# A two-layer gated transformer block on eight cores: expert weights in 12 pieces, each issued behind another round of scores, other arrays issued later, and stages in another order

## The chip, the cores and the metric

One Trainium2 chip, one program on all 8 of its cores. Each core takes 4 of the 32 sequences (256 tokens) and does all of the work for them; the cores exchange nothing. The metric is the time on the device of the slowest core, in microseconds, the median of several runs. The time before is 144.99 us, the median of 3 runs (144.68 to 145.25).

## The reference

`x` is 32 sequences of 64 tokens with 128 features. Two layers, each an attention-like block and a feed-forward block, all four with a gated residual:

```python
x = x + tanh(g_xattn[0]) * L0_xattn(layernorm(x), ctx, ctx)   # 16 heads of 64, 128 memory slots beside the 64 keys
x = x + tanh(g_ffn[0])   * L0_ffn(layernorm(x))               # three layers of +1/-1 weights, relu between
x = x + tanh(g_xattn[1]) * L1_xattn(layernorm(x), ctx, ctx)   # a recurrence over the 64 tokens
x = x + tanh(g_ffn[1])   * L1_ffn(layernorm(x))               # 32 experts of width 64, 8 chosen per token, and a shared one
```

The recurrence, per token t: `r = decay*r + k*v; inp = (q*r) @ Wi.T + bi; gate = sigmoid(inp @ Wg.T + bg); state = tanh((gate*state + (1-gate)*inp) @ A.T + inp @ Bm.T); out = state @ Wo.T + bo`. An expert computes `(silu(x @ wg.T) * (x @ wu.T)) @ wd.T`, weighed by its routing score. Gate, up and down weights of the 32 experts are 1 MB each in float32.

## The kernel before

All arithmetic is float32. A core's tokens are cut in two halves of the sequence, h = 0 (tokens 0 to 31 of each of its 4 sequences) and h = 1 (32 to 63), 128 tokens each.

Layer 0's attention runs in 16 rounds i, one per half and pair of heads. A round is: `scores` (L811, L815: 32 small matmuls on TensorE, s_s counts the rounds that are done), `max` on VectorE (L556, a row minimum of negated scores), `exp` on ScalarE (L428), `inv` on VectorE (L560), `norm_a` and `norm_b` on GpSimd (L330), `tr_p` on TensorE (L823, transposes), `evac_t` on VectorE (L565), `out` on TensorE (L836, L841), `evac_o` on ScalarE (L437) and `proj` on TensorE (L852). The projections of keys and queries (`keys`, `queries`, L768 and L770, placed by `place_k` and `place_q`), and of values (`values`, L757, evacuated at L548 with bias bv) stand between the first rounds. After 8 rounds half 0 goes on to its residual (`res0`, L591), the feed-forward layers (`L1`, `L2`, `L3`) and the recurrence (`step`, one matmul L916, a tanh L463, one VectorE operation L650 per token), while rounds 8 to 15 fill the engines beside it. Steps in IN_TILES are issued as two matmuls of half the columns. The experts are taken in chunks of 256 hidden units: `G` and `U` (gate and up products, L942 and L952), `silu`, `up`, `weigh`, `Th` (transpose, L963), `evac_h`, `dn` (down product, L982, four matmuls). `warm` stages are transposes of an identity (L763) into an unused bank, which keep TensorE busy.

The order of the work on each compute engine is written out by hand. PE_AT, ACT_AT, DVE_AT and POOL_AT give each stage its slots in the engine's list; `run` sorts by slot and calls them. An engine works through its list in order, each instruction waits for the semaphores it needs.

SyncE (SP) issues all input transfers from one queue, in the order of L289 to L307 and without any wait: head, front, the first keys of the memory, wkq1, wv, bv, the rest of mk_t, mv, wkq2, wo, signs, bo0, l1_w, bo1, the shared arrays, route_w, and gate_w, up_w and down_w as one transfer of 1 MB each. Then it waits for each half's result and writes it out. signs holds the +1/-1 weights as bytes; they are expanded by `ffn_w` on ScalarE (L414) and GpSimd (L338). bo0 is read by `bias0` on GpSimd (L358), l1_w first by `half_a` on VectorE (L581). The first reader of the expert weights is `G` number 0, slot 175 of 277 on TensorE.

Of the kernel before, what the change touches and what calls it, by code (L numbers as in the profile page):

```python
# [57 lines left out]
REST = HD - 2 * FRONT  # L58

# [13 lines left out]
    mask=(2, 5), keys=(1, 4, 9, 15, 19, 23, 26, 31), tr_x=(3,), queries=(6, 8, 13, 16, 18, 22, 27, 37), values=(7, 12, 14, 17),  # L73
    scores=(10, 11, 20, 24, 29, 33, 36, 42, 45, 50, 58, 60, 65, 76, 82, 83), tr_p=(21, 25, 30, 34, 39, 43, 48, 51, 59, 66, 75,
    79, 86, 90, 98, 104), out=(28, 32, 35, 41, 44, 49, 52, 55, 62, 81, 84, 91, 93, 100, 102, 110), proj=(38, 40, 46, 47, 53, 54,
    56, 57, 80, 88, 95, 96, 106, 107, 108, 112), T0=(61, 117), L1=(63, 64, 120, 122), L2=(67, 68, 69, 70, 71, 72, 73, 74, 126,
    128, 130, 132, 136, 138, 140, 142), L3=(77, 78, 146, 147), T1=(85, 155), Wi=(87, 158), Wg=(89, 162), Z=(92, 167), step=(94,
    97, 99, 101, 103, 105, 109, 111, 114, 116, 119, 121, 123, 125, 127, 129, 131, 133, 135, 137, 139, 141, 143, 145, 148, 150,
    152, 154, 157, 160, 164, 168, 170, 173, 176, 178, 181, 183, 185, 187, 189, 191, 193, 195, 197, 199, 202, 204, 207, 209, 211,
    213, 215, 217, 219, 220, 222, 223, 225, 228, 230, 232, 233), ro=(166, 234), T2=(171, 237), logit=(174, 239), G=(175, 179,  # L80
    182, 186, 190, 194, 201, 206, 214, 240, 242, 245, 248, 250, 253, 256, 260, 264), U=(177, 180, 184, 188, 192, 198, 203, 210,
    241, 243, 247, 249, 251, 254, 257, 263), Th=(196, 200, 205, 208, 216, 221, 226, 231, 244, 252, 255, 259, 261, 265, 267, 269,
    272, 273), dn=(212, 218, 224, 227, 229, 235, 236, 238, 246, 258, 262, 266, 268, 270, 271, 274, 275, 276), warm=(0, 113, 115,
    118, 124, 134, 144, 149, 151, 153, 156, 159, 161, 163, 165, 169, 172))
ACT_AT = dict(
    xt0=(0,), place_q=(1, 3, 5, 8, 10, 11, 17, 26), exp=(4, 6, 7, 9, 12, 13, 14, 15, 19, 20, 23, 24, 27, 28, 30, 31, 34, 35, 39,
    41, 44, 45, 47, 49, 51, 52, 53, 54, 57, 59, 63, 65), evac_o=(16, 21, 25, 29, 32, 36, 38, 40, 48, 55, 56, 61, 66, 69, 72,
    75), gates=(2,), ffn_w=(18, 22, 33, 37, 42), xt=(43, 79), relu1=(46, 83), relu2=(50, 94), inp=(58, 101), gate=(60, 103),
    tanh=(62, 64, 67, 68, 70, 71, 73, 74, 76, 77, 78, 80, 81, 82, 84, 85, 86, 87, 88, 89, 90, 91, 92, 93, 95, 96, 97, 98, 99,
    100, 102, 104, 105, 106, 107, 109, 110, 112, 114, 115, 117, 118, 119, 121, 123, 125, 126, 127, 128, 131, 132, 135, 137, 138,  # L90
    139, 140, 143, 144, 145, 146, 149, 151, 152, 154), sig=(108, 155), silu=(111, 113, 116, 120, 122, 130, 134, 136, 147, 156,
    158, 159, 160, 161, 163, 165, 168, 170), evac_h=(124, 129, 133, 141, 142, 148, 150, 153, 157, 162, 164, 166, 167, 169, 171,
    172, 173, 174))
DVE_AT = dict(
    place_k=(0, 2, 6, 10, 13, 17, 21, 27), values=(3, 8, 11, 12), max=(4, 7, 15, 18, 23, 26, 30, 33, 36, 38, 44, 47, 48, 53, 59,
    63), inv=(9, 14, 19, 22, 25, 29, 32, 35, 39, 42, 46, 50, 54, 57, 65, 72), evac_t=(16, 20, 24, 28, 31, 34, 37, 40, 43, 51,
    52, 56, 61, 66, 70, 75), scales=(1,), out_gate=(5,), half_a=(62,), scan=(45,), res0=(41, 79), norm0=(49, 84), res1=(55, 97),
    norm1=(58, 100), ret=(60, 103), drive=(64, 106), step=(67, 68, 69, 71, 73, 74, 76, 77, 78, 80, 81, 82, 83, 85, 86, 87, 88,
    89, 90, 91, 92, 93, 94, 95, 96, 98, 99, 101, 102, 104, 105, 107, 109, 110, 113, 114, 116, 118, 119, 121, 123, 125, 128, 130,
    131, 132, 133, 135, 137, 138, 139, 141, 142, 144, 145, 146, 147, 148, 149, 150, 152, 153, 154), res2=(108, 155), norm2=(112,  # L100
    157), xf=(111, 156), rt1=(115, 159), rt2=(122, 160), rt3=(124, 161), rt4=(126, 162), rt5=(127, 164), up=(117, 120, 129, 134,
    136, 140, 143, 151, 158, 163, 165, 166, 168, 169, 170, 171, 172, 173), res3=(167, 174))
# [955 lines left out]
```

## Time and profile before

| | |
|---|---|
| median of 3 runs | 144.99 us (144.68 to 145.25) |
| the profiled execution | 146.47 us |
| its span, slowest core (core 2) | 144.9 us |
| spans of cores 0 to 7 | 142.9, 142.8, 144.9, 137.2, 139.6, 144.5, 136.7, 143.4 us |
| mean granted TensorE clock of cores 0 to 7 | 0.952, 0.928, 0.918, 0.950, 0.963, 0.929, 0.975, 0.929 |
| busy on core 2: PE, PEld, DVE, ACT, POOL | 89, 72, 52, 39, 29% of the span |
| longest wait of PE on core 2 | 4.7 us before a score matmul (L811), releaser "issue" |

The span runs from a core's first instruction to its last; the time of the execution has 1.5 us around it. PE is TensorE's matmuls and PEld its weight loads, which overlap them; DVE is VectorE, ACT ScalarE, POOL GpSimd, SP SyncE. A name such as L811 is the line of the program. In the chain of waits each entry is the work that the end of the execution hung on at that time, followed back from the last instruction; "issue" there is time in which the engine waited for nothing that the profile shows.

### The profile page before, as it was taken

The numbers are of one execution on the slowest core, as the hardware profiler recorded it, in microseconds if no ns is written. First come the engines' busy times: TensorE is split into PE (matmuls) and PEld (weight loads), VectorE is DVE, ScalarE is ACT, GpSimd is POOL, SyncE is SP. The second block draws the span as 40 slices with busy tenths as digits, with TensorE's granted clock in tenths as the row PEclk, the third lists the DMA queues.
The fourth block names the chain that finished last, engine by engine and source line by source line (L and its number), as shares of the span: only waits on it lengthen the run. The fifth ranks groups of instructions, "written<-read, shape, count | busy, mean of one in ns | idle before, by whom it ended". The sixth has DMA issues, their size and how long they took to land.

```text
span 144.9 us, 3707 instructions; the slowest of 8 cores (136.7 to 144.9 us)
## 1 busy us (share of the span) xinstructions
PE 128.8 (89%) x1370; PEld 104.2 (72%) x1370; DVE 75.1 (52%) x283; ACT 56.8 (39%) x208; POOL 42.3 (29%) x76
## 2 busy tenths in 40 slices
PE   5989999339997999699989998999899789899993
PEld 5946578138884999577878877776587578787992
DVE  2545896412657648944531134467635313379830
ACT  3023759304574634453232132333416313124650
POOL 2100547920459645243010002100412201113640
PEclk9999999965899999999999999999959955569999
DMA  3999997994000000000000000000000000000000
GB/s 70 286 226 360 300 105 118 267 344 190 5 0 5 0 5 2 5 0 0 5 0 0 0 5 2 0 0 0 2 5 0 0 0 0 0 0 7 18 0 18
DMA packets 3121, 8.50 MB, mean 59 GB/s; under 512 B 480, under 2 KB 1440, under 8 KB 2720
## 3 DMA queue, kind: packets, MB, share of 16 engines
q1 hardware_dynamic: 3104, 8.28, 21.3%
q8 instruction: 11, 0.18, 0.5%
q14 instruction: 6, 0.05, 0.1%
HBM read 8.14 MB, written 0.13 MB: 57 GB/s over the span
## 4 chain that ended last, share of the span: by engine, by line
PE 76%; DVE 9%; issue 5%; DMA 4%; ACT 2%; SPq 1%; DVEq 0%; ACTq 0%
PE bank L982 7%; PE score_banks L916 6%; PE bank L823 6%; PE bank L916 5%; DMA wv<-in_wv 4%; PE bank L770 4%; PE bank L836 4%; PE score_banks L811 4%; PE bank L852 3%; PE bank L763 3%; PE score_banks L880 3%; PE bank L952 3%; PE bank L757 3%; PE bank L942 3%; PE score_banks L952 3%
## 5 line engine op out<-in xcount | busy, mean ns | idle before, releaser
L330 POOL TENSOR_TENSOR prob<-prob,inv_sum 128x256 f32<-128x256 f32 x32 | 19.2, 615 | 33.0 <-DVE inv_sum L560 33.0
L650 DVE SCALAR_TENSOR_TENSOR gated<-gate_th,state 128x4 f32<-128x4 f32 x63 | 11.1, 176 | 31.5 <-ACT state L463 31.2
L428 ACT ACTIVATE prob<-score_banks,row_min 128x256 f32<-128x256 f32 x32 | 15.0, 471 | 8.8 <-DVE row_min L556 4.6
L391 POOL TENSOR_TENSOR hid<-gu,chosen 128x256 f32<-128x256 f32 x16 | 9.7, 614 | 28.9 <-DVE gu L709 15.3
L916 PEld LDWEIGHTS score_banks<-gated,half_a 128*128 128x128 f32 (+1 forms) x74 | 11.3, 211 | 9.4 <-DVE gated L650 8.6
L763 PE MATMUL bank<-ident 128*128 128x128 f32 x74 | 13.7, 323 | 1.8 <-POOL ident L316 1.8
L556 DVE TENSOR_REDUCE row_min<-score_banks 128x2 f32<-128x512 f32 x16 | 11.0, 684 | 7.6 <-PE score_banks L815 7.4
L916 PE MATMUL score_banks<-gated,half_a 128*128 128x4 f32 (+1 forms) x74 | 12.4, 261 | 2.7 <-DVE gated L650 2.6
L322 POOL TENSOR_TENSOR rstd<-mean_var,minus_half 128x1 f32<-128x1 f32 (+1 forms) x7 | 4.0, 575 | 33.1 <-DVE mean_var L505 33.1
L463 ACT ACTIVATE state<-score_banks 128x4 f32<-128x4 f32 x32 | 5.7, 178 | 20.2 <-PE score_banks L916 20.1
L565 DVE COPY pt<-bank 128x512 f32<-128x512 f32 x16 | 10.9, 684 | 4.3 <-PE bank L823 3.5
L463 ACT ACTIVATE state<-bank 128x4 f32<-128x4 f32 x32 | 5.7, 178 | 18.5 <-PE bank L916 17.9
L982 PE MATMUL bank<-expert,h_t 128*128 128x128 f32 x64 | 12.5, 338 | 0.0
L811 PE MATMUL score_banks<-keys,q_t 64*32 64x128 f32 x256 | 8.1, 294 | 4.7 <-issue 4.7
L916 PEld LDWEIGHTS bank<-gated,half_a 128*128 128x128 f32 (+1 forms) x80 | 8.3, 164 | 5.4 <-DVE gated L650 3.2
L916 PE MATMUL bank<-gated,half_a 128*128 128x4 f32 (+1 forms) x80 | 10.9, 238 | 1.3 <-DVE gated L650 1.3
L763 PEld LDWEIGHTS bank<-ident 128*128 128x128 f32 x74 | 10.4, 167 | 1.9 <-issue 1.8
L982 PEld LDWEIGHTS bank<-expert,h_t 128*128 128x128 f32 x64 | 11.0, 245 | 0.1
L823 PE MATMUL bank<-ident,prob 128*128 128x128 f32 x64 | 10.7, 293 | 0.0
L811 PEld LDWEIGHTS score_banks<-keys,q_t 64*32 64x32 f32 x256 | 3.3, 108 | 7.1 <-issue 6.3
L823 PEld LDWEIGHTS bank<-ident,prob 128*128 128x128 f32 x64 | 7.7, 151 | 0.8 <-POOL prob L330 0.2
L420 ACT ACTIVATE q_t<-bank,neg_q 128x256 f32<-128x256 f32 x8 | 3.8, 474 | 10.9 <-PE bank L770 8.4
(172 smaller groups left out, 254.3 us busy)
## 6 DMA issues: line engine op xcount, KB each, us to landing
expert<-in_gate_w SPq DMA_DIRECT2D x1, 1024.0 KB, 20.0
expert<-in_up_w SPq DMA_DIRECT2D x1, 1024.0 KB, 21.0
expert<-in_down_w SPq DMA_DIRECT2D x1, 1024.0 KB, 22.4
wv<-in_wv SPq DMA_DIRECT2D x1, 512.0 KB, 6.5
bv_bc<-in_bv SPq DMA_DIRECT2D x1, 512.0 KB, 9.0
mv<-in_mv SPq DMA_DIRECT2D x1, 512.0 KB, 10.0
wkq<-in_wkq SPq DMA_DIRECT2D x1, 512.0 KB, 11.1
wo<-in_wo SPq DMA_DIRECT2D x1, 512.0 KB, 12.1
```

Of the source, the lines that this page charges most:

```text
L330: nc.gpsimd.tensor_tensor(pb, pb, inv_sum[:, i % 2, q:q + 1].to_broadcast([P, 2 * P]), ALU.mult).wait_op(s_inv, i + 1, GE).then_inc(s_pn, 1)
L391: nc.gpsimd.tensor_tensor(hid[:, k % RING, :].rearrange("p (e i) -> p e i", i=I), gu[:, k % RING, :].rearrange("p (e i) -> p e i", i=I), c ...
L428: nc.scalar.activation(prob[:, i % 2, q, :], B_S[i % 2][:, q, 0:2 * P], ACT.Exp, bias=row_min[:, i % 2, q:q + 1], scale=-1.0, accum_out=ro ...
L463: nc.scalar.activation(of_step(state[:, h, :], t), of_step(B_Z[h][:, 0:TH], t), ACT.Tanh).wait_op(s_z, t + 1, GE).then_inc(s_st, 1)
L556: nc.vector.tensor_reduce(row_min[:, i % 2, :], B_S[i % 2][:, :, 0:2 * P], AX.X, ALU.min).wait_op(s_s, i + 1, GE).then_inc(s_mx, 1)
L565: nc.vector.tensor_copy(pt[:, i % 2].rearrange("p q n c -> p (q n c)"), B_T[:]).wait_op(s_t, i + 1, GE).then_inc(s_pt, 1)
L650: nc.vector.scalar_tensor_tensor(out=gated[:, t % 2, :], in0=of_step(gate_th[:, n // SH, :], n), scalar=1.0, in1=of_step(state[:, t // SH, ...
L763: nc.tensor.transpose(idle[:, 0:P], ident[:], ident[:])
L811: nc.tensor.matmul(B_S[i % 2][rows, e, 0:P], q_t[hs, j, h, b], keys[hs, 0, j, :], start=True, stop=True)
L823: mm = nc.tensor.transpose(B_T[:, P * (2 * q + n):P * (2 * q + n) + P], prob[:, i % 2, q, P * n:P * n + P], ident[:]).wait_op(s_pn, NP * i ...
L916: mm = nc.tensor.matmul(of_step(B_Z[t // SH][cs, 0:TH], t), half_a[:, 0, cs], gated[:, (t - 1) % 2, :], start=False, stop=True, skip_group ...
L982: mm = nc.tensor.matmul(B_DN[:, 0:D], h_t[:, k % RING, P * i:P * i + P], expert[:, 2, P * m:P * m + P], start=m == 0, stop=False).wait_op( ...
```

## The change

Four things. The three expert arrays are each loaded in four transfers of 256 KB (2 KB of each partition) instead of one, and SP waits for one more finished round of scores before each: the first is issued when s_s is 6, the next at 7, and so on to 16, where the last three stand. Before signs SP waits for s_s 2, before l1_w for s_s 4. The readers wait for 64 instead of 16 on an expert array's semaphore. And the four slot tables, with WARM_AT and IN_TILES, are replaced by others: the same stages (one `warm` more), in another order.

```diff
+PIECES = 4
...
                 sp.dma_start(wo[:], a["wo"]).then_inc(s_wo, 16)
+                sp.wait_ge(s_s, 2)
                 sp.dma_start(signs[:], a["signs"]).then_inc(s_signs, 16)
                 sp.dma_start(bo0[:], a["bo0"].partition_broadcast(P)).then_inc(s_bo0, 16)
+                sp.wait_ge(s_s, 4)
                 sp.dma_start(l1_w[:], a["l1_w"]).then_inc(s_l1w, 16)
...
                 for n, w in enumerate(("gate_w", "up_w", "down_w")):
-                    sp.dma_start(expert[:, n, :], a[w]).then_inc(s_we[n], 16)
+                    for c in range(PIECES):
+                        at = slice(MT * P // PIECES * c, MT * P // PIECES * c + MT * P // PIECES)
+                        sp.wait_ge(s_s, min(6 + PIECES * n + c, NH * HP))
+                        sp.dma_start(expert[:, n, at], a[w][:, at]).then_inc(s_we[n], 16)
...
-                        pe.wait_ge(s_we[0], 16)
+                        pe.wait_ge(s_we[0], 16 * PIECES)
...
-                        pe.wait_ge(s_we[1], 16)
+                        pe.wait_ge(s_we[1], 16 * PIECES)
...
-                            pe.wait_ge(s_we[2], 16)
+                            pe.wait_ge(s_we[2], 16 * PIECES)
...
-    mask=(2, 5), keys=(1, 4, 9, 15, 19, 23, 26, 31), tr_x=(3,), queries=(6, 8, 13, 16, 18, 22, 27, 37), values=(7, 12, 14, 17),
-    scores=(10, 11, 20, 24, 29, 33, 36, 42, 45, 50, 58, 60, 65, 76, 82, 83), tr_p=(21, 25, 30, 34, 39, 43, 48, 51, 59, 66, 75,
+    mask=(1, 4), keys=(3, 6, 9, 14, 19, 24, 31, 37), tr_x=(2,), queries=(5, 7, 10, 13, 17, 23, 26, 32), values=(11, 15, 16, 18),
+    scores=(8, 12, 20, 22, 28, 29, 36, 40, 44, 52, 54, 61, 62, 77, 82, 83), tr_p=(21, 25, 30, 34, 38, 42, 45, 50, 55, 64, 67,
...
-IN_TILES = (8, 12, 17, 22, 24, 25, 26, 29, 30, 31, 54, 56, 61, 62)
+IN_TILES = (8, 9, 13, 20, 23, 24, 25, 26, 29, 30, 31, 39, 49, 55, 57, 60, 62)
```

Other slots that the prediction speaks of, before and after: on PE the 64 steps end at 233 and at 235, `dn` has (212, 218, 224, 227, 229, 235, 236, 238, 246, 258, ...) and (208, 214, 219, 221, 228, 234, 238, 249, 250, 262, ...); on ScalarE the first `ffn_w` has 18 and 16; on GpSimd `ffn_w` has (16, 24, 25) and (12, 19, 23), `bias0` (10, 12) and (8, 22); on VectorE `half_a` has 62 and 39, `max` starts (4, 7, 15) and (2, 6, 14), `out_gate` has 5 and 49.

## Rows read from the trace of the kernel before

**Rows 1.** The page of core 2: the span, then line | busy us, mean ns | idle before

```profile
span 144.9 us, 3707 instructions; the slowest of 8 cores (136.7 to 144.9 us)
...
L916 PE MATMUL score_banks<-gated,half_a 128*128 128x4 f32 (+1 forms) x74 | 12.4, 261 | 2.7 <-DVE gated L650 2.6
...
L982 PE MATMUL bank<-expert,h_t 128*128 128x128 f32 x64 | 12.5, 338 | 0.0
```

**Rows 2.** Spans and mean granted clock by core

```profile
core 0: 142.9 us, clock 0.952
...
core 2: 144.9 us, clock 0.918
...
core 4: 139.6 us, clock 0.963
...
core 6: 136.7 us, clock 0.975
```

**Rows 3.** Chain of waits, core 2: start us, length us, what

```profile
26.48 4.70 issue
...
44.09 0.36 DVE head L591
```

**Rows 4.** The same chain on core 0

```profile
28.16 3.07 issue
...
44.05 0.36 DVE head L591
```

**Rows 5.** The same chain on core 4

```profile
28.98 1.97 issue
...
41.26 0.36 DVE head L591
```

**Rows 6.** The same chain on core 6

```profile
26.85 0.87 issue
...
38.27 0.36 DVE head L591
```

**Rows 7.** Stretches, cores 2 and 4: us, busy by engine, PEclk, DMA share, GB/s

```profile
31.00:38.00 7.00, 6.82 (x95) 5.74 (x95) 2.66 (x5) 2.15 (x8) 1.19 (x2) 0.57 0.47 194
...
31.00:38.00 7.00, 7.00 (x180) 5.92 (x181) 4.29 (x8) 4.60 (x17) 3.71 (x5) 1.00 0.03 11
```

**Rows 8.** DMA queues, core 2, 28.5 to 29.0 us: packets, MB, share

```profile
q8 instruction: 1, 0.02, 14.5%
```

**Rows 9.** DMA queues, core 6, 25.0 to 25.5 us

```profile
q8 instruction: 1, 0.02, 13.8%
```

**Rows 10.** SP's own queue, core 2: start us, length us of each issue

```profile
6.42 0.61 SPq L299 DMA_DIRECT2D signs<-in_signs  x1
...
10.47 0.69 SPq L305 DMA_DIRECT2D route_w<-in_route_w  x1
...
11.20 1.45 SPq L307 DMA_DIRECT2D expert<-in_gate_w  x1
```

**Rows 11.** DMA issues, core 2: size, us from issue to landing

```profile
expert<-in_gate_w SPq DMA_DIRECT2D x1, 1024.0 KB, 20.0
...
signs<-in_signs SPq DMA_DIRECT2D x1, 448.0 KB, 12.4
...
route_w<-in_route_w SPq DMA_DIRECT2D x1, 16.0 KB, 17.8
```

**Rows 12.** More stretches of core 2, columns as in rows 7

```profile
20.00:25.00 5.00, 5.00 (x135) 3.87 (x116) 3.69 (x9) 4.42 (x17) 3.00 (x6) 1.00 0.88 97
...
28.00:32.00 4.00, 0.82 (x26) 0.63 (x26) 0.00 (x0) 0.00 (x0) 1.83 (x2) 0.78 0.98 322
...
45.00:65.00 20.00, 17.56 (x312) 15.11 (x311) 14.40 (x38) 9.25 (x36) 10.25 (x17) 1.00 0.01 3
```

**Rows 13.** PE's first product with wv, cores 2 and 0: start, length, [idle before]

```profile
9.63 1.10 PE L757 MATMUL bank<-wv,front 128*128 128x512 f32 x2 [0.45 <-DMA wv<-in_wv]
...
11.63 1.10 PE L757 MATMUL bank<-wv,front 128*128 128x512 f32 x2 [1.76 <-DMA wv<-in_wv]
```

More of the change, by code:

```diff
@@ L77 @@
[L77 to L84, printed above, removed]
-ACT_AT = dict(
[L86 to L92, printed above, removed]
@@ new lines @@
+    130, 131, 133, 135, 137, 139, 140), L3=(78, 79, 144, 146), T1=(85, 156), Wi=(87, 159), Wg=(89, 163), Z=(93, 168), step=(95,
+    98, 100, 102, 104, 106, 109, 111, 114, 116, 118, 121, 123, 125, 127, 129, 132, 134, 136, 138, 141, 143, 145, 147, 149, 151,
+    153, 155, 158, 161, 165, 169, 171, 174, 176, 179, 181, 184, 186, 188, 189, 191, 193, 195, 198, 200, 203, 205, 207, 209, 210,
+    212, 215, 218, 220, 222, 223, 226, 227, 229, 232, 233, 235), ro=(167, 236), T2=(172, 237), logit=(177, 239), G=(175, 180,
@@ new lines @@
+    183, 187, 192, 197, 202, 206, 224, 241, 243, 245, 247, 251, 253, 257, 259, 266), U=(178, 182, 185, 190, 194, 199, 204, 211,
+    242, 244, 246, 248, 252, 256, 258, 263), Th=(196, 201, 213, 216, 217, 225, 230, 231, 240, 254, 255, 260, 261, 264, 268, 269,
+    272, 274), dn=(208, 214, 219, 221, 228, 234, 238, 249, 250, 262, 265, 267, 270, 271, 273, 275, 276, 277), warm=(0, 113, 115,
+    117, 120, 126, 142, 148, 150, 152, 154, 157, 160, 162, 164, 166, 170, 173))
+ACT_AT = dict(
+    xt0=(1,), place_q=(2, 3, 6, 7, 10, 12, 18, 23), exp=(4, 5, 8, 9, 11, 13, 14, 15, 19, 20, 24, 25, 27, 28, 31, 32, 34, 35, 39,
+    40, 41, 43, 47, 48, 49, 51, 53, 55, 57, 60, 62, 64), evac_o=(17, 22, 26, 29, 33, 36, 37, 38, 50, 54, 56, 61, 65, 69, 72,
+    75), gates=(0,), ffn_w=(16, 21, 30, 42, 44), xt=(45, 80), relu1=(46, 84), relu2=(52, 92), inp=(58, 101), gate=(59, 103),
+    tanh=(63, 66, 67, 68, 70, 71, 73, 74, 76, 77, 78, 79, 81, 82, 83, 85, 86, 87, 88, 89, 90, 91, 93, 94, 95, 96, 97, 98, 99,
+    100, 102, 104, 105, 106, 107, 108, 110, 112, 113, 116, 117, 118, 119, 120, 121, 123, 125, 127, 128, 130, 131, 133, 134, 137,
+    139, 141, 142, 143, 146, 147, 149, 150, 153, 154), sig=(109, 155), silu=(111, 114, 115, 122, 126, 132, 135, 140, 145, 157,
+    158, 159, 160, 161, 162, 166, 167, 171), evac_h=(124, 129, 136, 138, 144, 148, 151, 152, 156, 163, 164, 165, 168, 169, 170,
@@ L93 @@
     172, 173, 174))
 DVE_AT = dict(
[L95 to L98, printed above, removed]
@@ L107 @@
-WARM_AT = ((1, 24), (3, 2), (3, 4), (3, 3), (3, 4), (3, 4), (3, 4), (3, 4), (3, 4), (3, 4), (3, 3), (3, 2), (3, 1), (3, 1), (3, 3), (3,
-           4), (3, 3))
-IN_TILES = (8, 12, 17, 22, 24, 25, 26, 29, 30, 31, 54, 56, 61, 62)
+    place_k=(0, 1, 4, 11, 13, 17, 25, 29), values=(5, 8, 10, 12), max=(2, 6, 14, 16, 21, 24, 28, 32, 35, 40, 41, 46, 52, 55, 60,
+    63), inv=(7, 9, 18, 20, 23, 27, 31, 34, 37, 43, 45, 51, 53, 58, 66, 70), evac_t=(15, 19, 22, 26, 30, 33, 36, 38, 42, 47, 48,
+    57, 62, 65, 71, 75), scales=(3,), out_gate=(49,), half_a=(39,), scan=(54,), res0=(44, 80), norm0=(50, 92), res1=(56, 97),
@@ new lines @@
+    norm1=(59, 100), ret=(61, 103), drive=(64, 106), step=(67, 68, 69, 72, 73, 74, 76, 77, 78, 79, 81, 82, 83, 84, 85, 86, 87,
+    88, 89, 90, 91, 93, 94, 95, 96, 98, 99, 101, 102, 104, 105, 107, 109, 110, 112, 114, 115, 117, 119, 121, 123, 125, 127, 129,
+    131, 132, 134, 135, 136, 137, 138, 139, 141, 143, 145, 146, 147, 149, 150, 151, 153, 154, 155), res2=(108, 156), norm2=(113,
+    158), xf=(111, 157), rt1=(116, 159), rt2=(118, 160), rt3=(122, 161), rt4=(126, 162), rt5=(128, 163), up=(120, 124, 130, 133,
```

17 lines of the change are left out of this document (8 added, 9 removed).

## The prediction, made before the change was run

> **What bounds the kernel now.** I read the spans of all cores first, then the chain of waits of the slowest core, then the same chain on other cores, then the DMA view. The page gives 144.9 us for the slowest core, and TensorE (PE) is busy nearly all of it [rows 1]. But the eight cores, which run the same program, don't take the same time: core 2 takes 144.9 us, core 0 142.9, core 4 139.6, core 6 136.7 [rows 2]. So some 8 us of the slowest core are not work that the program needs. The chain of core 2 says where they are: at 26.48 us PE stops for 4.70 us with the entry "issue", that is, waiting for nothing that the profile shows, in the middle of a run of score matmuls [rows 3]. The same entry is 3.07 us on core 0 at 28.16, 1.97 us on core 4, 0.87 us on core 6 [rows 4 to 6]. A PE that stops inside one uninterrupted list of matmuls has no semaphore to wait for; what it can lack is its next instructions. The DMA view has a queue "q8 instruction" with packets of 0.02 MB. On core 2 one of them starts between 28.5 and 29.0 us, and PE goes on at 31.18; on core 6 one starts between 25.0 and 25.5, and PE goes on at 27.72 [rows 3, 6, 8, 9]. So from the start of that transfer to the next matmul it is 2.2 to 2.7 us on both, and the length of the gap is set by how late the transfer starts.
>
> What it starts behind is bulk traffic. SP issues everything in one go: signs at 6.42, gate_w at 11.20 [rows 10]. On core 2 signs land 12.4 us after their issue (18.8), route_w, the last small array, at 10.47 + 17.8 = 28.3, and gate_w 20.0 us after issue, at 31.2 [rows 10, 11]. The 16 DMA engines are 0.88 busy from 20 to 25 us while only 97 GB/s move, and 0.98 busy at 322 GB/s from 28 to 32 [rows 12]. Three megabytes of expert weights, which nobody reads before the first gate product far behind, stand in line when the code is wanted.
>
> The gap costs more than its length. After it core 2 has a mean granted clock of 0.57 from 31 to 38 us: most of that stretch ran at 1.2 instead of 2.4 GHz. Core 4, with a gap of 1.97 us, kept 1.00 [rows 7]. From the end of the gap to the first residual (L591) core 2 needs 44.09 - 31.18 = 12.91 us, core 6 38.27 - 27.72 = 10.55, core 0 44.05 - 31.23 = 12.82, core 4 41.26 - 30.95 = 10.31 [rows 3 to 6]. So what follows the gap costs about 2.3 us on the two cores where it was long, and nothing where it was short.
>
> **The base without the gap.** Span, less gap, less what the stretch to L591 took above 10.55: core 2: 144.9 - 4.70 - 2.36 = 137.8; core 0: 142.9 - 3.07 - 2.27 = 137.6; core 4: 139.6 - 1.97 + 0.24 = 137.9; core 6: 136.7 - 0.87 = 135.8. The slowest is 137.9.
>
> **The change part by part.**
> (1) Experts in 12 pieces of 256 KB, the first behind the sixth round of scores, the others one round each. The old order has rounds 4 and 5 at slots 29 and 33 and round 6 at 36; the new one 28, 29, 36. Round 6 is where PE ran dry, and the stages ahead of it are the same in number and kind except for one query and one key product exchanged, so the code that is missing is missing at the same place. Round 6 runs at 26.48 on core 2 and round 5 just ahead of it, so no expert byte is issued before about 24 us (an estimate from that row); the fetch finds at most the small arrays ahead of it. Of the 4.70 + 2.36 = 7.06 us on core 2 I take all but 0.3 as gone; the ends are 0 and 7.06. Where the gap goes, the normal pace of the rounds is next, and PE is already full there (core 6 is the row for that).
> (2) The pieces themselves: at 322 GB/s [rows 12] one takes 0.8 us. SP stands in waits between them; behind it in its queue are only later pieces and the output, whose own wait ends last. The last piece waits for round 15, slot 83 of PE; the first gate product has slot 175, behind more than thirty steps of the recurrence: cost 0. The cover is those 92 slots; without it each microsecond of lateness would count in full.
> (3) signs and bo0 behind round 1, l1_w, bo1, the shared arrays and route_w behind round 3. Round 1 comes right behind values(0), which starts at 9.63 us on core 2 and 11.63 on core 0 [rows 13], so signs is issued some 6 to 7 us later than now but still 5 us before its present landing at 18.8, with the same bytes ahead of it in the queue: it lands as before. Its first reader on ScalarE stands behind the eighth exponential in both orders, the first on GpSimd one round earlier than now. l1_w has its first reader in half_a, moved from slot 62 to 39 of VectorE, still behind the ninth round. add_bias0 moves from slot 10 to 8 of GpSimd and reads bo0; a late bo0 would hold the normalisation behind it, by 0 to 1 us. I take 0. Six issues of some 0.7 us each follow round 3, from about 18 to 22 us by my estimate: route_w can't land before 23.
> (4) The order up to the values: values(0) moves from slot 7 to 11 of PE, behind one round of scores and three projections. PE waits 0.45 us for wv on core 2 and 1.76 us on core 0 [rows 13]. Work is pulled into that wait: 0 to 0.45 us gained on core 2, 0 to 1.76 on core 0. I take 0 on core 2 and 1 on core 0. Core 4 is like core 0 and drops with it, so core 2 at 137.8 becomes the slowest.
> (5) The rest of the order: of the 18 down-projection groups twelve instead of thirteen come after the last recurrence step. A full group is four matmuls of 0.338 us, with overlap at most 1.35 us [rows 1]; the one that moves ahead stands just before the last step and delays that, so -0.5 to +0.5. Three more steps are issued in two halves, each two matmuls more at 0.24 to 0.26 us [rows 1]: 0 to +1.5 us were nothing hidden; most of it is, as the recurrence waits for its tanh anyway. One more warm stage fills idle slots. I take +0.1 for all of it, ends -1.0 and +1.0.
>
> Sum for core 2: 137.8 + 0.3 + 0 + 0.1 = 138.2 us of span. The profiled execution took 146.47 for a span of 144.94, 1.53 more, and the median of the unprofiled runs is 144.99, 1.48 below the profiled one. So span and median agree here within 0.1, and the forecast is 138.2 us (profiled 139.7).
>
> The Trainium skill, "Runtime: NRT & Kernel Launch", Instruction fetch mechanics, says that an engine's code comes in blocks of 16 KiB over a DMA queue of the sequencer's own, during execution, and calls this fetch hidden. The block's size agrees with the 0.02 MB packet; that it is hidden does not agree with a gap of 4.70 us. "DMA: Bandwidth & Descriptors", Queues, rings and completion order, says that a DMA engine takes turns between queues packet by packet, so a fetch would wait for little of the bulk. By these two the gap is not made by the experts, and the time would be that of the second rival below.
>
> **Rivals.**
> A: part of the gap stays. The small arrays are still there, issued just when the code is wanted, and on core 2 they were the slow part: 97 GB/s between 20 and 25 us, route_w landing at 28.3 [rows 10 to 12]. If the fetch has to let all of them pass, it starts near 28 and PE goes on at 30.3 to 30.7, a gap of about 4 instead of 4.7, with the low clock behind it: 137.9 + 4 + 2 = 143.9 at worst. For it: the start of the fetch on core 2, 28.5 to 29.0, lies right behind that landing. Against: gate_w was moving by then too, landing at 31.2. Half way, a gap of 2 us without a low clock (as core 4 had), gives 139.9. Between 139.3 and 143.9: chance 0.30.
> B: the change doesn't do what it says, the gap has another cause (by the two rules above, or the code is simply asked for too late): then it stays whole, the order moves the time by less than 0.7, and the result is 144.3 to 145.7, at 145.0. For it: even core 6 has 0.87 us of gap [rows 6]. Against: the four cores with the same code have gaps from 0.87 to 4.70 us, which a fixed cause would not give. Chance 0.06.
> C: slower. The pieces now lie where DMA was quiet: 0.01 busy from 45 to 65 us [rows 12], and the code for what follows round 6 must be fetched while they run. If a fetch is held up by any transfer in flight rather than by the bytes ahead, the one gap becomes several of that kind: each 7.06 us with its clock, two of them give 137.9 + 14.1 = 152.0. It decides from two such gaps on; one alone gives 145. Against: a piece is over in 0.8 us, and the slack of a fetch must be more than that, since core 6 lost only 0.87 us with a megabyte array moving. Chance 0.04.
> D: the order is worth more than I grant, PE work before the values counts in full on all cores and the tail gains too: 135.8 - 1 + 0.1 for a core like 6, but the slowest of eight stays about a microsecond above: 134.8 to 136.5, at 136. Chance 0.08.
>
> **How the numbers follow.** The forecast, 136.5 to 139.3 with 138.2 in it, has 0.52. With A 0.30, B 0.06, C 0.04 and D 0.08 that makes 1. The range 135.9 to 141.5 holds the forecast, half of D and some three quarters of A, 0.52 + 0.04 + 0.23 = 0.79, the 8 in 10 that are wanted. About 0.5% (0.7 us) is what a measurement here can tell from no change. Faster is the forecast, A and D: 0.90; same is B: 0.06; slower is C: 0.04.
>
> **What would show it.** Step 1: no "issue" entry above 1 us near the sixth or seventh round of scores on any core, the q8 packet starting before 24.5 us, granted clock 1.00 from 30 to 40 us, L591 at 37 to 39 us, and the spans of the eight cores within 3 us. Step 2: no wait for an expert array on PE. Step 3: no wait for signs, bo0 or l1_w above 0.3 us. Step 4: PE's wait for wv on core 0 below 0.8 us. Step 5: L591 to the end as long as now, 98.5 us (core 6) to 100.8 (core 2). It is wrong if gaps of 2 us or more remain (A, B), if several stand between 30 and 60 us (C), or if L591 is early and the rest is more than 1 us longer.

## The result, and the profile after

The changed kernel takes 138.80 us (median of 4 runs, 138.27 to 141.08) against 145.12 us (median of 4, 144.68 to 146.14): the ratio is 0.952, with a 95% interval of 0.942 to 0.963. The profiled execution took 138.79 us, its slowest core 137.3. Two later sets of runs of the same kernel gave ratios of 0.968 (0.961 to 0.975) and 0.952 (0.947 to 0.958).

A median over the slowest of eight cores hangs on single cores. So a second number is used below beside it: the mean span of all cores over all executions of a set. It is 141.2 to 141.5 us for the kernel before in three sets, and 135.8, 136.0 and 136.2 for the changed one. The ratios leave out executions in which one die stands out; the medians and the mean spans hold them.

The spans and clocks of the cores after, which answer to [rows 2]:

```profile
core 0: 137.3 us, clock 0.948
core 1: 133.6 us, clock 0.987
core 2: 135.3 us, clock 0.962
...
core 4: 135.6 us, clock 0.960
...
core 6: 135.9 us, clock 0.962
```

The eight lie between 133.6 and 137.3 us, where before they lay between 136.7 and 144.9. The slow cores lost most; core 6, which had hardly a gap, lost 0.8 us.

The chain of waits of core 0, the slowest one after (start us, length us, what); it answers to [rows 3, 4]:

```profile
5.08 11.32 DMA wkq<-in_wkq
16.45 0.70 PE bank L776 x2
...
37.15 1.39 issue
```

The gap of 4.70 us at 26.48 is gone, on this core and on the others. Two things have come forward. The chain now begins with the landing of wkq2, at 16.4 us here and at 16.0 to 17.3 on the seven cores where it does so, where it began with wv or bv before. And a small gap stands near 37 us, 1.39 us long here, 0.3 to 0.8 on four other cores' chains.

What SP issued, and how long it took to land, on core 0; these answer to [rows 10, 11]:

```profile
13.55 0.33 SPq L301 DMA_DIRECT2D signs<-in_signs  x1
...
22.06 0.58 SPq L308 DMA_DIRECT2D route_w<-in_route_w  x1
23.70 8.42 SPq L313 DMA_DIRECT2D expert<-in_gate_w  x4
35.38 6.27 SPq L313 DMA_DIRECT2D expert<-in_up_w  x4
```

```profile
expert<-in_gate_w SPq DMA_DIRECT2D x4, 256.0 KB, 3.4
...
signs<-in_signs SPq DMA_DIRECT2D x1, 448.0 KB, 6.2
...
route_w<-in_route_w SPq DMA_DIRECT2D x1, 16.0 KB, 3.6
```

These transfers now land 3 to 6 us after their issue instead of 12 to 20: behind signs nothing stands long in line. (Two pieces, not three as the section on the change has it, wait for s_s 16: 6 + 4n + c reaches 16 with the eleventh.) signs lands at 13.55 + 6.2 = 19.8, a microsecond later than on core 2 before. The code transfer that core 2 of before started between 28.5 and 29.0 us [rows 8] is in this window of the DMA queues (packets, MB, share), 23.0 to 23.5 us on core 0:

```profile
q8 instruction: 1, 0.02, 10.9%
```

Over the eight cores its start lies between 23.4 and 24.8 us; before it lay between 24.5 and 29.7. And these stretches of core 0 (us, busy by engine, PEclk, DMA share, GB/s) answer to [rows 7, 12]:

```profile
20.00:25.00 5.00, 5.00 (x97) 3.91 (x98) 3.73 (x8) 4.30 (x15) 2.93 (x5) 1.00 0.41 114
28.00:32.00 4.00, 4.00 (x103) 3.35 (x102) 3.10 (x8) 3.07 (x11) 2.66 (x6) 1.00 0.35 115
31.00:38.00 7.00, 6.07 (x157) 5.01 (x151) 5.50 (x12) 3.99 (x19) 5.97 (x8) 1.00 0.53 109
45.00:65.00 20.00, 19.29 (x286) 16.47 (x284) 11.52 (x36) 8.79 (x37) 8.12 (x15) 1.00 0.23 55
```

DMA is 0.41 and 0.35 busy where it was 0.88 and 0.98, the granted clock from 31 to 38 us is 1.00 where it was 0.57, and the expert weights now move between 24 and some 58 us, beside the scores.

### The profile page after: what moved, and what is told of

Its sections match the earlier page's. It is cut to its first block, busy times and chain, and to the rows that moved or that the text cites. A ratio compares the mean times of both kernels' runs of the same rounds, so it can differ in the third digit from the quotient of the medians.

```text
span 137.3 us, 3750 instructions; the slowest of 8 cores (133.6 to 137.3 us)
## 1 busy us (share of the span) xinstructions
PE 124.6 (91%) x1380; PEld 100.5 (73%) x1380; DVE 74.7 (54%) x283; ACT 56.3 (41%) x208; POOL 42.5 (31%) x76
## 4 chain that ended last, share of the span: by engine, by line
PE 74%; DMA 8%; DVE 5%; ACT 4%; issue 3%; SPq 3%; DVEq 0%; ACTq 0%
DMA wkq<-in_wkq 8%; PE score_banks L922 7%; PE bank L988 6%; PE bank L922 6%; PE bank L829 5%; PE bank L842 4%; PE score_banks L817 4%; PE bank L769 3%; PE score_banks L948 3%; PE bank L948 3%; PE bank L958 3%; PE score_banks L886 3%; PE bank L858 3%; PE bank L776 3%; PE bank L886 3%
## 5 line engine op out<-in xcount | busy, mean ns | idle before, releaser
L656 DVE SCALAR_TENSOR_TENSOR gated<-gate_th,state 128x4 f32<-128x4 f32 x63 | 11.1, 176 | 29.7 <-ACT state L469 29.2
L336 POOL TENSOR_TENSOR prob<-prob,inv_sum 128x256 f32<-128x256 f32 x32 | 19.3, 625 | 23.6 <-DVE inv_sum L566 23.6
L922 PEld LDWEIGHTS score_banks<-gated,half_a 128*128 128x128 f32 (+1 forms) x78 | 9.6, 183 | 9.2 <-DVE gated L656 8.1
L769 PE MATMUL bank<-ident 128*128 128x128 f32 x78 | 14.6, 326 | 1.8 <-POOL ident L322 1.8
L922 PE MATMUL score_banks<-gated,half_a 128*128 128x4 f32 (+1 forms) x78 | 11.6, 246 | 2.8 <-DVE gated L656 2.6
L769 PEld LDWEIGHTS bank<-ident 128*128 128x128 f32 x78 | 10.9, 167 | 1.9 <-issue 1.7
L988 PE MATMUL bank<-expert,h_t 128*128 128x128 f32 x64 | 11.3, 311 | 0.0
L829 PE MATMUL bank<-ident,prob 128*128 128x128 f32 x64 | 9.9, 278 | 0.0
L988 PEld LDWEIGHTS bank<-expert,h_t 128*128 128x128 f32 x64 | 9.7, 219 | 0.1
L817 PE MATMUL score_banks<-keys,q_t 64*32 64x128 f32 x256 | 7.2, 281 | 0.4 <-ACT prob L434 0.4
L842 PE MATMUL bank<-pt,mv 128*64 128x128 f32 x64 | 7.0, 296 | 0.3 <-issue 0.2
L858 PE MATMUL bank<-wo,o_t 128*128 128x128 f32 x32 | 5.9, 293 | 1.4 <-issue 1.4
```

Of the source, the lines that this page charges most:

```text
L336: nc.gpsimd.tensor_tensor(pb, pb, inv_sum[:, i % 2, q:q + 1].to_broadcast([P, 2 * P]), ALU.mult).wait_op(s_inv, i + 1, GE).then_inc(s_pn, 1)
L656: nc.vector.scalar_tensor_tensor(out=gated[:, t % 2, :], in0=of_step(gate_th[:, n // SH, :], n), scalar=1.0, in1=of_step(state[:, t // SH, ...
L769: nc.tensor.transpose(idle[:, 0:P], ident[:], ident[:])
L817: nc.tensor.matmul(B_S[i % 2][rows, e, 0:P], q_t[hs, j, h, b], keys[hs, 0, j, :], start=True, stop=True)
L829: mm = nc.tensor.transpose(B_T[:, P * (2 * q + n):P * (2 * q + n) + P], prob[:, i % 2, q, P * n:P * n + P], ident[:]).wait_op(s_pn, NP * i ...
L842: nc.tensor.matmul(B_O[es, 0:TH], mv[:, hs], pt[:, i % 2, e, 0, :], start=True, stop=False)
```

## The experiments

Theory Q, tested in all of them: PE stops because its next code stands in line behind bulk transfers that are already issued, so what matters is what has been issued when the code is asked for. The rivals are O (it is the order of the stages that removed the gap), S (it is the size of each transfer) and, for single runs, those named in the expectations. In all kernels "first residual" is the VectorE instruction at L591, L597 in the changed one.

**Order alone.** The slot tables of after with SP's list of before.

```diff
-                sp.wait_ge(s_s, 2)
...
-                sp.wait_ge(s_s, 4)
...
-                    for c in range(PIECES):
-                        at = slice(MT * P // PIECES * c, MT * P // PIECES * c + MT * P // PIECES)
-                        sp.wait_ge(s_s, min(6 + PIECES * n + c, NH * HP))
-                        sp.dma_start(expert[:, n, at], a[w][:, at]).then_inc(s_we[n], 16)
+                    sp.dma_start(expert[:, n, :], a[w]).then_inc(s_we[n], 16)
```

> The new slot tables with the transfers of before: everything issued at once, experts as three transfers of 1 MB. Theory Q (PE's code stands in line behind bulk traffic that is already issued): the gap of PE in score round 6 stays, 3 to 5 us on most cores with a low clock behind it, the second large code transfer starts at 27 to 30 us instead of 23.4 to 24.8. The order itself is worth some 1 us, so about 143.5 us (142.5 to 145). Rival O (the new order is what removed the gap, since it asks for the code earlier or later): no gap above 1 us and 138 to 140 us.

Measured: 143.73 us (143.28 to 144.87), ratio 0.989 (0.975 to 1.003), mean span 139.8. The chain of core 0 and its DMA queue from 29.8 to 30.3 us:

```profile
26.90 5.43 issue
```

```profile
q8 instruction: 1, 0.02, 12.0%
```

The gap is there on all eight cores, 0.4 to 5.4 us, and the second code transfer starts at 25.2 to 30.2 us. O falls: the order doesn't remove the gap. The order is worth 1.6 us of mean span nevertheless (141.4 to 139.8); by the medians alone it could be nothing, as the ratio's interval includes 1.

**Transfers alone.** The changed kernel with the slot tables, WARM_AT and IN_TILES of before.

```diff
-    mask=(1, 4), keys=(3, 6, 9, 14, 19, 24, 31, 37), tr_x=(2,), queries=(5, 7, 10, 13, 17, 23, 26, 32), values=(11, 15, 16, 18),
+    mask=(2, 5), keys=(1, 4, 9, 15, 19, 23, 26, 31), tr_x=(3,), queries=(6, 8, 13, 16, 18, 22, 27, 37), values=(7, 12, 14, 17),
...
-IN_TILES = (8, 9, 13, 20, 23, 24, 25, 26, 29, 30, 31, 39, 49, 55, 57, 60, 62)
+IN_TILES = (8, 12, 17, 22, 24, 25, 26, 29, 30, 31, 54, 56, 61, 62)
```

> The transfers of after (waits before signs, l1_w and each of the 12 pieces) with the slot tables of before. Theory Q: the gap goes, second code transfer at 23.5 to 25 us, L597 (first residual) at 37 to 38.5 us, and the time is 138 to 139.5 us; the difference to after is what the order is worth, 0 to 1.5 us either way. Rival O: the gap stays, 144 to 146 us.

Measured: 140.30 us (139.84 to 145.67), ratio 0.965 (0.947 to 0.982), mean span 137.4. The spans of three of its cores:

```profile
core 2: 137.4 us, clock 0.944
...
core 4: 135.7 us, clock 0.950
core 5: 138.7 us, clock 0.938
```

The time is 0.8 us above the 138 to 139.5 expected. The profiled spans end at 138.7; the prediction's base without the gap was 137.8 for core 2 and 137.9 for the slowest, and here core 2 takes 137.4. Second code transfer at 22.2 to 24.7 us, first residual at 36.1 to 37.7. The two halves of the change, alone, give 1.6 and 4.0 us of mean span, together 5.3: nearly a sum.

**The experts late, but whole.** Before, with one wait added ahead of each 1 MB transfer.

```diff
                 for n, w in enumerate(("gate_w", "up_w", "down_w")):
+                    sp.wait_ge(s_s, 6 + 4 * n)
                     sp.dma_start(expert[:, n, :], a[w]).then_inc(s_we[n], 16)
```

> Before, with one edit: each expert array is still one transfer of 1 MB, but waits for rounds 6, 10 and 14. signs and the small arrays are issued at once as before. If only the delay of the experts counts, as Q has it: gap in round 6 gone or below 1 us, 138 to 139.5 us, like dma_only. If the size of what is in flight counts too (rival S): the gap in round 6 goes, but code transfers later than 24 us meet 1 MB in flight (3.3 us at 322 GB/s), with new gaps of 1 to 3 us at 30 to 50 us on some cores, 140 to 142 us. If the small arrays were what the code waited for, 142 to 144 us.

Measured: 142.64 us (141.12 to 143.14), ratio 0.980 (0.962 to 0.998), mean span 138.3. The second code transfer starts at 21.8 to 24.1 us and round 6 has no gap, so the experts were what that transfer had waited for, and not the small arrays, which are issued at once here. But the third starts at 29.2 to 32.3 us instead of 27.4 to 29.2 in "transfers alone", and a later gap appears on four cores, on core 0:

```profile
33.13 1.43 issue
```

So a megabyte issued at once is still enough to hold up the code asked for while it moves. Whether that is the size of the transfer or the bytes issued at one moment, this run can't tell; the next one can. The expectation for this was 140 to 142 us; the median is 0.6 above it.

**Pieces, but at once.** Before, with 12 transfers of 256 KB and no wait.

```diff
-                    sp.dma_start(expert[:, n, :], a[w]).then_inc(s_we[n], 16)
+                    for c in range(PIECES):
+                        at = slice(MT * P // PIECES * c, MT * P // PIECES * c + MT * P // PIECES)
+                        sp.dma_start(expert[:, n, at], a[w][:, at]).then_inc(s_we[n], 16)
```

> Before, with the experts in 12 transfers of 256 KB (2 KB rows), issued at once without any wait. Q: the same bytes are in line, the gap stays, 144 to 146 us (a little later even, for smaller packets). Rival S (small pieces let the code through): no gap above 1 us, 138 to 140 us.

Measured: 146.44 us (143.44 to 149.05), mean span 141.5, the kernel before in the same runs 146.39 and 141.4. Gaps of 1.7 to 5.8 us on all cores, core 7:

```profile
26.65 5.81 issue
```

S falls: cutting the transfers does nothing while all of them stand in line. The bytes issued ahead count, not the size of one transfer.

**The same pieces, too early.** The changed kernel with one edit.

```diff
-                        sp.wait_ge(s_s, min(6 + PIECES * n + c, NH * HP))
+                        sp.wait_ge(s_s, 4)
```

> The changed kernel with the one edit that all 12 pieces wait for round 4 only, so that 3 MB stand in line from 24 us on, after the code for round 6 has been asked for (some 22.7 us) or just at that time. Theory Q: the code that is asked for next starts later (third transfer at 30 to 33 instead of 28 to 29 us, fourth maybe too) and a gap of 1 to 4 us appears in round 6 or between 30 and 38 us on most cores: 139.5 to 142.5 us. Rival O (the order has made the kernel safe against this): same as the changed kernel within 0.7 us.

Measured: 145.71 us (143.58 to 147.23), against 145.17 for the kernel before, and 141.3 of mean span: all of the gain is gone. The second code transfer is still early (23.6 to 24.6 us), the third starts at 32.2 to 35.5 us instead of 27.5 to 33.1, and every core has a gap of 3.5 to 5.3 us one block of code later. Core 7, its chain and then two stretches:

```profile
32.71 5.29 issue
```

```profile
24.00:32.00 8.00, 7.73 (x176) 6.22 (x168) 6.06 (x13) 6.32 (x22) 6.46 (x10) 1.00 0.88 172
36.00:42.00 6.00, 3.99 (x27) 3.48 (x27) 1.55 (x3) 1.29 (x5) 1.13 (x2) 0.51 0.24 84
```

Bulk at 0.88 of the DMA engines before the gap, the clock at half after it. This is the clearest of the runs: one number in SP's waits moves the gap by 6 us and brings back its whole price. The time is above the 139.5 to 142.5 expected, as all cores had a gap and none a short one.

**The changed kernel again**, for the runs beside it.

> The changed kernel itself, run beside the next three so that they can be compared on one chip: 137.5 to 139.5 us, second code transfer at 23 to 25 us, first residual L597 at 38.5 to 39.6 us, gaps of at most 1.5 us near 37 us.

Measured: 140.79 us (139.37 to 141.25), ratio 0.968. It was above the expected range. Core 2 had a second code transfer at 27.1 us, waited 2.7 us for wkq2 and took 139.7 us of span; core 4 had this in its chain, the longest leftover gap of the three sets:

```profile
37.92 1.94 issue
```

**Pieces behind steps of the recurrence.**

```diff
-                        sp.wait_ge(s_s, min(6 + PIECES * n + c, NH * HP))
+                        sp.wait_ge(s_st, 2 * (PIECES * n + c) + 1)
```

> The changed kernel with the one edit that the 12 pieces wait for steps of the recurrence (1, 3, 5, ... 23 of s_st) and not for rounds of scores. PE uses its code more slowly there (one block in 10 to 15 us). Q: the leftover gaps near 37 us (0.3 to 1.4 us on five of eight cores) go, nothing comes in their place, and the slowest core gains 0.5 to 1.5 us: 136.5 to 138.5 us by median. Rival E (a piece in the recurrence disturbs the steps or the experts come too late for the first gate product): 0.5 to 3 us slower than the changed kernel, with a PE wait for expert at G.

Measured: 138.45 us (137.68 to 141.50), mean span 135.5 against 136.0 for the changed kernel beside it. By the medians that is 2.3 us faster than the changed kernel beside it (140.79), by the mean spans 0.5, hardly more than the 0.4 by which three sets of the changed kernel differ. One gap of 0.29 us is left in the chains of the eight cores, and no wait for an expert array. The changed kernel has gaps between 35 and 42 us on five, four and three of eight cores in its three profiles; with the pieces behind steps, here and in the combined kernel below, two of sixteen cores have one, of 0.29 us. So these gaps were the pieces' doing, and E falls. The slowest cores are now those that wait for wkq2, core 1 by this row of PE's waits (us in total, times, longest):

```profile
PE bank L776 <- DMA wkq<-in_wkq: 2.9, 1, 2.9
```

**wkq2 earlier.**

```diff
+                sp.dma_start(wkq2[:], a["wkq2"]).then_inc(s_w2, 16)
                 sp.dma_start(keys[:, 0, 2:HP, :], a["mk_t"][:, 2:HP, :]).then_inc(s_mk, 16)
                 sp.dma_start(mv[:], a["mv"]).then_inc(s_mv, 16)
-                sp.dma_start(wkq2[:], a["wkq2"]).then_inc(s_w2, 16)
```

> The changed kernel with wkq2 issued ahead of mk_t and mv instead of behind. In the changed kernel the chain of seven cores starts with wkq2's landing near 16.4 us. If the late first residual (39 against 37 us in dma_only) is due to that wait, L597 comes 1 to 2 us earlier and the time falls by 1 to 1.5 us. If it is due to one more round of scores and transposes that the new order puts ahead of the last projection of half 0 (1.2 us of PE work), L597 gains at most the 0.3 to 1.1 us that PE waits for wkq2, and the time 0 to 0.8 us.

Measured: 139.28 us (138.53 to 139.51), by the medians 1.5 us faster than the changed kernel beside it, by the mean spans 0.3 (135.7 against 136.0). The wait for wkq2 is gone on all cores, the first residual is at 39.6 us on average, against 39.1 and 39.9 in the two profiles of the changed kernel by then. So the late first residual of the new order is not due to wkq2, as "transfers alone" has it at 37.0. What the wait itself cost can't be read here: up to the first residual the granted clock was 0.95 on average in this profile and 0.99 in the one beside it.

**Order again, side by side.** The changed kernel and "transfers alone" in the same five rounds.

> The changed kernel again, in five rounds beside the next three: 138 to 140.5 us. The two sets of rounds so far gave 138.8 and 140.8, so that what the order alone is worth can only be read against this run.

> The slot tables of before with the transfers of after, beside the changed kernel. By the profiles the order gives 1.4 us on the slowest core (138.7 against 137.3) and on the mean of the eight (136.9 against 135.5): 1 to 2 us slower than after_third. Rival N (the order gives nothing that a measurement can tell, its earlier recurrence is paid back in a later first residual and a longer end): within 0.7 us.

Measured: 139.34 us (138.89 to 142.39), ratio 0.952 (0.947 to 0.958), mean span 136.2; and 141.31 (139.57 to 144.43), ratio 0.962 (0.954 to 0.969), mean span 137.3. The intervals overlap; the mean spans, of 48 core spans each, differ by 1.1 us, after 137.4 against 135.8 in the first sets. The order is worth about 1.1 to 1.6 us. N is not excluded by the medians, but by the stages below it is unlikely.

This profile of "transfers alone" also holds a gap in round 6, although no more than the small arrays and one piece had been issued. The chain of its core 4, and its code transfer in the window from 25.2 to 25.7 us:

```profile
26.24 2.79 issue
```

```profile
q8 instruction: 1, 0.02, 29.5%
```

Of 16 engines in 0.5 us, 29.5% is 2.4 us, where the packet of [rows 8] took 1.2. It didn't start late (25.2 us), it was slow, with small arrays and the first piece in flight, and core 4 took 140.7 us. The smaller gaps of the changed kernel at 28 and 32 us (0.8 to 1.1 us on one core of each set) have such packets of 2.2 to 2.6 us too. So holding the bulk back makes the large gap rare and short; it doesn't exclude it.

**The old split steps.**

```diff
-IN_TILES = (8, 9, 13, 20, 23, 24, 25, 26, 29, 30, 31, 39, 49, 55, 57, 60, 62)
+IN_TILES = (8, 12, 17, 22, 24, 25, 26, 29, 30, 31, 54, 56, 61, 62)
```

> The changed kernel with the 14 split steps of before instead of 17. By the prediction three more splits cost 0 to 1.5 us, mostly hidden: the time is the same within 0.3 us. If splitting is part of why the recurrence is 1.9 us shorter than with the old tables (57.9 against 59.8 us from the first to the last tanh), taking splits away lengthens that stretch by 0.3 us or more. The other slots stay, so the stretch stays below 59 us in either case.

Measured: 144.28 us (140.32 to 147.56), mean span 137.1 against 136.2. Nothing of the kind was expected. Single cores stand out in every one of the six executions, so this median hangs on them. The spans of the profiled execution say where it is:

```profile
core 3: 135.3 us, clock 0.955
core 4: 137.2 us, clock 0.950
core 5: 142.4 us, clock 0.880
core 6: 137.8 us, clock 0.950
```

Seven cores are like those of the changed kernel, and one is 5 us longer. Stretches of that core, columns as above:

```profile
93.00:98.00 5.00, 5.00 (x18) 4.14 (x19) 2.37 (x10) 1.34 (x6) 1.80 (x3) 0.56 0.01 2
98.00:103.00 5.00, 5.00 (x19) 4.30 (x18) 1.21 (x5) 1.39 (x6) 0.61 (x1) 0.50 0.01 3
...
118.00:123.00 5.00, 3.28 (x17) 2.66 (x18) 1.46 (x7) 0.64 (x4) 0.74 (x2) 0.50 0.00 0
123.00:128.00 5.00, 5.00 (x17) 4.19 (x16) 3.88 (x23) 1.32 (x4) 0.07 (x1) 0.52 0.00 0
```

The clock falls to half at 93.6 us and stays there for 34 us; all cores of all kernels here have such a stretch in the late recurrence, but mostly of 3 to 14 us. Over the six executions 9 of 48 cores have a mean clock below 0.92, at least one in five of the six. Over the 15 executions of the changed kernel (120 cores) none has, the lowest is 0.928. The 14 split steps alone don't make it common, though: with them and the old order, "transfers alone" has it on 2 of 80 cores, one of them with 27 us at half clock from 99.0 us on and a span of 142.2. On the seven other cores there is no difference to claim: from the first to the last tanh they take 58.4 us on average, 58.3 in the changed kernel of the same set. What stands is how often a core falls into the long low clock. That with the three extra split steps it did not happen in 15 executions is what the runs show; why it stays away, and why the new order with 14 split steps has it so much more often than the old one, is open.

**Combined.** wkq2 early, the pieces behind steps, and the small arrays that nobody wants yet moved back.

```diff
+                sp.dma_start(wkq2[:], a["wkq2"]).then_inc(s_w2, 16)
                 sp.dma_start(keys[:, 0, 2:HP, :], a["mk_t"][:, 2:HP, :]).then_inc(s_mk, 16)
...
-                sp.dma_start(shared_gu[:], a["shared_gu"]).then_inc(s_ws, 16)
-                sp.dma_start(shared_down[:], a["shared_down"]).then_inc(s_wsd, 16)
+                sp.wait_ge(s_s, 8)
                 sp.dma_start(route_w[:], a["route_w"]).then_inc(s_wr, 16)
...
-                        sp.wait_ge(s_s, min(6 + PIECES * n + c, NH * HP))
+                        sp.wait_ge(s_st, 2 * (PIECES * n + c) + 1)
...
+                sp.dma_start(shared_gu[:], a["shared_gu"]).then_inc(s_ws, 16)
+                sp.dma_start(shared_down[:], a["shared_down"]).then_inc(s_wsd, 16)
```

> The changed kernel with wkq2 ahead of mk_t and mv, the 12 pieces behind steps 1, 3, ... 23 of the recurrence, route_w behind round 8 and the shared arrays behind the pieces. What stands in line when PE asks for its code in rounds 4 to 9 is then only l1_w and bo1. Expected: no gap above 0.5 us on any core, no wait for wkq2 above 0.3 us, second code transfer at 22.5 to 24.5 us, L597 at 38 to 39 us, and 0.5 to 2 us less than after_third, 137 to 138 us. If the late code was not due to the small arrays and pieces any more, gain below 0.5 us.

Measured: 138.17 us (137.47 to 138.57, 7 runs), ratio 0.946 (0.942 to 0.951), mean span 135.3 against 136.2 for the changed kernel in the same rounds. It is 0.2 us above the 137 to 138 expected, the fastest kernel of the study, and the steadiest: 1.1 us between its fastest and slowest run, 3.5 for the changed one. It joins three edits, so what each of them gives is not told apart here. Second code transfer at 22.1 to 23.3 us, the longest gap of the chains 0.29 us, no wait for a transfer on PE. Three stretches of its core 0:

```profile
20.00:25.00 5.00, 5.00 (x96) 3.88 (x96) 3.17 (x7) 4.01 (x14) 2.97 (x5) 0.94 0.33 82
28.00:32.00 4.00, 4.00 (x104) 3.35 (x103) 3.10 (x8) 3.06 (x11) 2.66 (x6) 1.00 0.03 6
45.00:65.00 20.00, 18.87 (x279) 15.81 (x279) 11.70 (x38) 8.38 (x36) 7.38 (x15) 1.00 0.24 67
```

## Why the prediction was right, and where it was not

138.2 us was forecast and 138.8 measured, inside 135.9 to 141.5, and the forecast's own case (136.5 to 139.3) is what happened. Its main step held, and the small ones did not all. That the number came so close is in part luck: two terms of 1.5 us each were missing and cancelled, as the last paragraph of this section shows.

Step 1, the gap: held. "Transfers alone" isolates it. It took 4.0 us of mean span and left the slowest core at 138.7, the mean of the first residual at 37.0 us, where the prediction's base puts core 2 at 44.09 - 7.06 = 37.0. The marks named for it came only in part in the changed kernel's profile: clock 1.00 from 31 to 38 as forecast, but the code transfer at up to 24.8 us (24.5 forecast), the first residual at 38.6 to 39.6 (37 to 39), and the spans within 3.7 us (3). The place was right too: round 6, in both orders. Rival A lived on: in the three sets of the changed kernel a gap of 0.8 to 1.1 us stood at 28 or 32 us on single cores, and the second set of "transfers alone" had one of 2.79 us, above the 2 us at which the prediction would have called itself wrong. Rival B falls with the edits that move the gap. The Trainium skill ("Runtime: NRT & Kernel Launch", Instruction fetch mechanics) has the fetch as mostly hidden, and the trace of "the same pieces, too early" shows 5.29 us of it in the open. The Trainium skill ("DMA: Bandwidth & Descriptors", Queues, rings and completion order) has a DMA engine take turns between queues packet by packet; a code transfer that starts some 5 us later with 3 MB issued ahead (28.6 against 23.8 us, the medians of the eight cores before and after) does not look like one that waits for a few packets.

Step 2, the pieces at cost 0: missed. They were priced only against SP's queue and their own readers, and the later code transfers were given to rival C alone, as an affair of several large gaps. The runs show the middle: one short gap near 37 us on three to five of eight cores, 0.3 to 1.9 us, which goes when the pieces move behind the steps. In mean span that is 0.5 us.

Step 3, signs and the small arrays later: held; no wait for them on any engine, and signs at 19.8 us. Behind round 3 stand five issues of 0.3 to 0.6 us, not six of 0.7, from 20.2 to 22.6 us. What the small arrays still cost in line was not isolated.

Step 4, the values later: the wait for wv went as foreseen, from 0.50 us on average in "transfers alone" to 0.04, but it gave nothing. What was late next is wkq2, which PE waited for 0.49 us on average in the changed kernel, 0.2 to 1.1 on seven cores, against 0.06 in "transfers alone", and up to 2.9 in later profiles. The step asked only for the array that it moved away from.

Step 5, the rest of the order at +0.1: wrong as a term, and its mark ("L591 to the end as long as now") failed: 96.4 us on average instead of 99.4. The means over eight cores of the profiled executions show that four numbers moved, all outside what was priced:

| us | start to first residual | to first tanh | to last tanh | to the end |
|---|---|---|---|---|
| before | 42.1 | 19.0 | 59.5 | 20.9 |
| transfers alone | 37.0 | 19.1 | 59.8 | 21.0 |
| order alone | 43.3 | 16.6 | 58.3 | 21.8 |
| after | 39.1 | 16.4 | 57.9 | 22.1 |
| combined | 38.7 | 16.5 | 57.6 | 22.1 |

Against "transfers alone" the new order pays 2.1 us before the first residual and 1.1 us behind the last tanh, and gains 2.7 and 1.9 between: 1.4 us net. Both columns of gain and loss are there with either list of transfers. The first pair is in part a move: one round of scores and one of transposes stand ahead of the last projection of half 0 instead of behind it. PE is 1.0 us busier before the first residual and 1.3 us less busy behind it up to the first tanh; the rest is 1.1 us more waiting before and 1.4 us less behind. In core 2 the marks are these, VectorE's first residual and ScalarE's first and last tanh of the changed kernel:

```profile
38.76 0.35 DVE L597 SCALAR_TENSOR_TENSOR head<-bank,gates,head 128x128 f32<-128x128 f32 x1 [0.86 <-PE bank L858]
```

```profile
55.12 0.18 ACT L469 ACTIVATE state<-bank 128x4 f32<-128x4 f32 x1
...
112.63 0.18 ACT L469 ACTIVATE state<-score_banks 128x4 f32<-128x4 f32 x1 [1.21 <-PE score_banks L922]
```

The longer end can be read from the lists. Both have `ro`, the last readout, right behind the last step and `T2`, the transpose of the next norm, at 237; the old list has two down-projection groups between them (235, 236), the new one none. Core 2 of "transfers alone", then core 2 of the changed kernel:

```profile
117.24 1.92 PE L988 MATMUL bank<-expert,h_t 128*128 128x128 f32 x8
118.95 0.42 PE L865 MATMUL score_banks<-ident,x_n 128*128 128x128 f32 x1
```

```profile
115.09 0.47 PE L865 MATMUL score_banks<-ident,x_n 128*128 128x128 f32 x1 [1.44 <-DVE x_n L532]
```

The new order waits 1.44 us for VectorE's norm on every core, and the old one has down products to do. The prediction counted this group, twelve instead of thirteen behind the last step, and gave it -0.5 to +0.5; the stretch has one group less and is 1.1 us longer, since what counts is where a group stands and not how many there are. For the rest it took the new order as a permutation without effect.

Most of the shorter recurrence goes with the clock. Between the first and the last tanh it stood at half for 3.2 us on average in the changed kernel and for 8.5 in "transfers alone", and over all profiled cores each microsecond of that goes with 0.3 us more between these marks, in either order. The 5.2 us less make some 1.6 of the 1.9 us (an estimate from these slopes); at equal time in the low clock the new order is 0.2 to 0.4 us shorter. The split steps don't make the gain on the cores with an ordinary clock (58.4 us with the old ones, 58.3 with the new). Why the low clock is shorter there is open.

The conversion between profiled time and median missed too: 1.48 us were taken off because the profiled execution of before was that much above its median. That was chance: after, the two agree (138.79 and 138.80), and the kernel before has medians of 145.12 to 146.39 in the sets. So the sum came out for reasons that it did not hold. The gap-free kernel is "transfers alone", with a slowest span of 138.7 where the sum had 138.1 (base and leftover): 0.6 more. The order gave -1.4 where it had +0.1: 1.5 less. And the time is 1.5 us above the span where it had 0: 1.5 more. The last two cancel, and the 0.6 is what the forecast missed by.

## What to carry to other kernels

A transfer issued long before its data is wanted isn't free even if it ends in time: an engine's own code comes over the same DMA engines, and a long line of bulk makes it late. Look for "issue" entries inside runs of instructions without a semaphore, compare the cores, and look for the instruction queue's packet; then issue bulk where the code lasts long per block, here in the recurrence (on core 0 after, code packets start 4 to 9 us apart up to 63 us, and 15 to 24 us apart from there to 119). When a list of slots is replaced, compare what stands between the marks of the chain, and what covers each wait that follows them; and ask for each array, not only the one that the chain shows now, when it lands.

## What the runs showed of the hardware

The gap's length varies from core to core with the same program, 0.9 to 4.7 us on the four cores of [rows 3 to 6] and 0.3 to 5.3 on all eight; that is how it gave itself away. What does not vary is the time from the start of the code packet to the next matmul: 2.2 to 2.5 us on the seven cores of before with a gap above 0.5 us, 2.4 to 2.6 on the eight of "the same pieces, too early". Behind the slow packets of 2.2 to 2.6 us it was 3.5 to 3.8.

There is a granted clock between the two levels. In several profiled executions it was 0.81 for 3.5 to 15 us, beginning 15 to 20 us into the span, on neighbouring cores at once: on cores 2 and 3 alone in "order alone", on all eight in "the experts late, but whole". On core 7 of that one, columns as above:

```profile
12.00:17.00 5.00, 5.00 (x78) 3.09 (x76) 4.42 (x11) 2.81 (x10) 0.98 (x2) 1.00 1.01 322
17.00:22.00 5.00, 5.00 (x83) 3.72 (x83) 3.96 (x10) 2.35 (x10) 2.30 (x5) 0.85 0.58 174
22.00:27.00 5.00, 5.00 (x102) 3.76 (x100) 2.94 (x8) 4.29 (x13) 3.73 (x8) 0.81 0.01 3
27.00:32.00 5.00, 5.00 (x104) 4.18 (x102) 3.39 (x8) 2.88 (x12) 4.41 (x6) 0.81 0.57 208
```

PE was busy all the time before and in it. It appeared in kernels with both orders and with both lists of transfers, so it is no part of the change. The Trainium skill ("TensorE: Matmul & The Clock Gate", Seeing it yourself) names a state of a whole die at 13/16 when several of its cores run dense matmuls. The level agrees (13/16 is 0.81); the whole die does not always, since only cores 2 and 3 showed it in "order alone".

A low clock in the late recurrence is common, 3 to 14 us at half in nearly every core. It lasted 27 us on one core of "transfers alone" and 34 us on one with the old split steps in the new order, and both ended 4 us or more behind most others.
